# Cross-attention in a decoder layer: a new order of maximum products and turned keys, and softmax denominators inverted by VectorE at full width

**Profiler page.** The page is one execution under the profiler, slowest core; times in us unless marked ns, Lnnn a source line. Parts: engine busy times, 40 slices in busy tenths (PEclk is TensorE's granted clock), DMA queues, the critical chain, the costliest instruction groups (busy, mean ns, idle before and its releaser), DMA issues. The chain is left out here.

```text
span 2966.1 us, 46990 instructions
## 1 busy us (share of the span) xinstructions
PE 2656.2 (90%) x15794; PEld 1573.0 (53%) x15794; DVE 1725.8 (58%) x3045; ACT 1108.8 (37%) x1733; POOL 1794.7 (61%) x695
## 2 busy tenths in 40 slices
PE   7999689999799999999999999999999999999488
PEld 4555366767444545555444545454444544455288
DVE  6888577787455455555555555545555555544276
ACT  3332134444223434434434433434434434344133
POOL 1554458888536566765666666766766566767311
PEclk9999789999879999999999999999999999999699
DMA  3000055656622232223222332223222332220111
GB/s 114 17 22 17 20 164 164 180 164 169 162 52 60 65 73 50 55 55 79 59 55 56 69 68 50 55 56 82 54 55 55 69 68 50 56 62 21 36 38 40
DMA packets 310371, 210.37 MB, mean 71 GB/s; under 512 B 200054, under 2 KB 289354, under 8 KB 310176
## 3 DMA queue, kind: packets, MB, share of 16 engines
q1 hardware_dynamic: 310304, 209.51, 29.4%
HBM read 149.98 MB, written 59.48 MB: 71 GB/s over the span
## 5 line engine op out<-in xcount | busy, mean ns | idle before, releaser
L1596 POOL TENSOR_TENSOR x_acc<-x_acc,x_prob 120x1600 f32<-120x1600 f32 (+1 forms) x320 | 1160.5, 3626 | 330.8 <-ACT x_prob L1614 329.4
L1709 DVE TENSOR_REDUCE x_mx<-x_ring 115x1 f32<-115x480 f32 (+3 forms) x1344 | 823.6, 655 | 563.4 <-PE x_ring L1848 563.1
L1614 ACT ACTIVATE x_prob<-x_scores 120x800 f32<-120x800 f32 (+1 forms) x768 | 619.5, 837 | 723.7 <-PE x_scores L1780 715.5
L1800 PE MATMUL x_context<-x_prob,x_kv 120*64 120x400 f32 (+1 forms) x3072 | 627.9, 531 | 0.0
L1848 PE MATMUL x_ring<-x_kh,x_qm 64*115 64x480 f32 (+3 forms) x1344 | 489.9, 445 | 108.7 <-DVE x_mx L1709 50.3
L1848 PEld LDWEIGHTS x_ring<-x_kh,x_qm 64*115 64x115 f32 (+1 forms) x1344 | 199.2, 176 | 356.8 <-DVE x_mx L1709 312.6
L1596 POOL TENSOR_TENSOR x_acc<-x_prob 121x1600 f32<-121x1600 f32 x32 | 114.3, 3572 | 369.4 <-ACT x_prob L1614 369.4
L1780 PE MATMUL x_scores<-x_qh,x_dh 64*120 64x400 f32 (+1 forms) x1536 | 321.3, 398 | 0.3 <-ACT x_prob L1614 0.3
L1800 PEld LDWEIGHTS x_context<-x_prob,x_kv 120*64 120x64 f32 (+1 forms) x3072 | 191.3, 139 | 244.8 <-issue 181.3
L1780 PE MATMUL x_scores<-x_qh,x_dl 64*120 64x400 f32 (+1 forms) x1536 | 278.8, 344 | 0.0
L1780 PE MATMUL x_scores<-x_ql,x_dh 64*120 64x400 f32 (+1 forms) x1536 | 277.8, 343 | 0.0
(11 more groups left out here) (172 smaller groups left out, 3355.6 us busy)
## 6 DMA issues: line engine op xcount, KB each, us to landing
x_kr<-scratch_kr SPq DMA_DIRECT2D x64, 363.0 KB
x_kd<-scratch_kd SPq DMA_DIRECT2D x64, 332.8 KB
x_rden<-scratch_rden SPq DMA_DIRECT2D x68, 200.0 KB, 3.4
scratch_qh<-q_qsh SPq DMA_DIRECT2D x64, 200.0 KB, 3.8
scratch_ql<-q_qsl SPq DMA_DIRECT2D x64, 200.0 KB, 3.8
x_qm<-scratch_qh SPq DMA_DIRECT2D x64, 200.0 KB, 3.3
x_qh<-scratch_qh SPq DMA_DIRECT2D x64, 200.0 KB, 4.9
x_ql<-scratch_ql SPq DMA_DIRECT2D x64, 200.0 KB, 5.4
```

Of the source, the lines that this page charges most:

```text
L1596: pool.tensor_tensor(acc[0:rows, parity], first, prob[0:rows, c % PR], ALU.add).then_inc(acc_done.sem, 1)
L1614: act.activation(prob[0:rows, c % PR, u * HALF:(u + 1) * HALF].rearrange("p (j s) -> p j s", j=2), psc[0:rows, u, :, 0:BANK], ACT.Exp).the ...
L1709: dve.tensor_reduce(mx[0:block_rows(r), t * MB + r, i:i + 1], ring[0:block_rows(r), bank, 0:b - a], AX.X, ALU.max).then_inc(rg.read[bank], 1)
L1800: mm = pe.matmul(pav[DC * s:DC * s + DC, j, 0:BANK], kv[0:rows, parity, c], prob[0:rows, c % PR, cols], start=c == 0, stop=c == LC - 1)
```

**Timings so far.**

| What | us |
|---|---|
| median of three runs | 2975.4 |
| profiled execution | 2967.93 |
| its span in the trace | 2966.1 |
| TensorE (PE) busy | 2656.2 (90%) |
| VectorE (DVE) busy | 1725.8 (58%) |
| ScalarE (ACT) busy | 1108.8 (37%) |
| GpSimd (POOL) busy | 1794.7 (61%) |
| idle of VectorE before the maximum reductions, nearly all ended by TensorE | 563.4 |
| one slot of the cross-attention, from 1515.66 to 1575.60 | 59.94 |

**Task.**

```python
# x: (32, 100, 256); kv_c: (32, 1444, 64); 16 heads
q_r = ...                                   # queries, 64 wide per head, rotated and absorbed
kv_r = kv_c * cos + rotate_half(kv_c) * sin
scores = einsum('bhsr,blr->bhsl', q_r, kv_r)     # w_kr is absorbed in q_r
attn = softmax(scores, axis=-1)
ctx_c = einsum('bhsl,bld->bhsd', attn, kv_r)
out = x + (ctx_c @ w_kc_kv, all heads) @ Wo.T
```

**Modification.** In the cross-attention: (a) the list of units is ordered anew. A step that had "scores 0, maximum pair, scores 1, maximum pair, context" now has "maximum pair, scores 0, scores 1, maximum pair, context". The first step of a slot has the first maximum pair, which the second step had as its third, and all three dT units, with the output product between the first and the second. ScalarE copies those three before the step's exponentials. (b) The round trip of the denominators through memory is gone. VectorE inverts them where they stand, in four instructions of 128 x 200, two after the maxima of step 6 and two after those of step 8. Both multiplications by the inverses now stand in step 11.

In the stage of queries and keys: GpSimd's longest products and sums are made in two halves, and VectorE's key differences are taken one turn later.

```diff
-        k_terms = sig("k_terms", 3 * GB)
-        k_rotated = sig("k_rotated", GB)
+        k_terms = sig("k_terms", 4 * GB)
+        k_rotated = sig("k_rotated", 2 * GB)
...
-                pool.tensor_tensor(kt1[:], kraw[:, i % 2], cosk[:], ALU.mult).then_inc(k_terms.sem, 1)
+                for part in (slice(0, LC // 2), slice(LC // 2, LC)):
+                    pool.tensor_tensor(kt1[:, part], kraw[:, i % 2, part], cosk[:, part], ALU.mult).then_inc(k_terms.sem, 1)
...
-                pool.tensor_tensor(krot[:, i % 2], kt1[:], kt2[:], ALU.add).then_inc(k_rotated.sem, 1)
+                for part in (slice(0, LC // 2), slice(LC // 2, LC)):
+                    pool.tensor_tensor(krot[:, i % 2, part], kt1[:, part], kt2[:, part], ALU.add).then_inc(k_rotated.sem, 1)
...
-                    if p % 2 == 0 and p > 0:
-                        key_steps(k, p // 2 - 1)
+                    if p % 2 == 1 and p >= 3:
+                        key_steps(k, (p - 3) // 2)
+                    if p == 1 and not is_first(k):
+                        key_steps(k - 1, GB - 1)
...
-        order = []
-        for c in range(LC):
-            if c == 0:
-                order.append([("kT", 2), ("out",), ("context",), ("scores", 0), ("scores", 1), ("dT", 0), ("dT", 1)])
-                continue
-            count = 0 if c == LC - 1 else 3 if c == 1 else 2
-            own = [("scores", 0)]
-            own += next(pairs) if count > 0 else []
-            own += [("scores", 1)]
-            own += [u for _ in range(count - 1) for u in next(pairs)]
-            own += [("dT", 2)] if c == 1 else [("mT",), ("kT", 0), ("kT", 1)] if c == LC - 1 else []
-            own += [("context",)]
-            own += [("den", c - 4)] if c in (4, 5) else []
-            order.append(own)
+        order = [[("kT", 2), ("dT", 0), ("out",), ("dT", 1), ("dT", 2), ("context",), *next(pairs),
+                  ("scores", 0), ("scores", 1)]]
+        for c in range(1, LC):
+            last = c == LC - 1
+            order.append([*([] if last else next(pairs)), ("scores", 0), ("scores", 1),
+                          *([("mT",), ("kT", 0), ("kT", 1)] if last else next(pairs)), ("context",),
+                          *([("den", c - 4)] if c in (4, 5) else [])])
...
-            def invert(n):
-
-                bank, value = rg.place(n, ("den", 1))
-                sp.wait_ge(rg.read[bank], value)
-                sp.dma_start(d["den"]..., dens[0:DC + 1:DC]...)
-                sp.wait_ge(den_stored.sem, den_stored.at(n, 16))
-                sp.dma_start(few[:], d["den"]...)
-                sp.wait_ge(den_inverted.sem, den_inverted.at(n, 1))
-                sp.dma_start(d["rden"]..., few[:])
-                sp.wait_ge(rden_stored.sem, rden_stored.at(n, 16))
-                for s in range(2):
-                    sp.dma_start(rden[DC * s:DC * s + DC]..., d["rden"]....broadcast_to([DC, HALF]))
...
                         if made_at(n, ("kT", 2)):
                             copy_keys(n, 2)
+                            for i in range(3):
+                                copy_steps(n, 1 - parity, i)
...
-            def invert(n):
-
-                dve.wait_ge(den_loaded.sem, den_loaded.at(n, 16))
-                dve.reciprocal(few[:], few[:]).then_inc(den_inverted.sem, 1)
+            def invert(n, j, half):
+
+                bank, value = rg.place(n, ("den", j))
+                dve.wait_ge(rg.read[bank], value)
+                cols = slice(half * (BANK // 2), (half + 1) * (BANK // 2))
+                dve.reciprocal(rden[:, j, cols], dens[:, j, cols]).then_inc(rden_ready.sem, 1)
...
-                    if c == 7:
-                        invert(n)
-                    if c >= LC - 2:
-                        normalise(n, c - (LC - 2))
+                    if c in (6, 8):
+                        invert(n, (c - 6) // 2, 0)
+                        invert(n, (c - 6) // 2, 1)
+                    if c == LC - 1:
+                        for j in range(2):
+                            normalise(n, j)
```

More of the change, by code:

```diff
@@ L924, in load_k @@
             def load_k(k, j):
-                wait(sp, k_terms.sem, k_terms.at(k, 3 * (j - 1)))
+                wait(sp, k_terms.sem, k_terms.at(k, 4 * (j - 1)))
                 rows = d["ctx"][bass.ds(k * GB + j, 1)].rearrange("b l e -> (b l) e")
@@ L1004, in rope_products @@
                 pool.wait_ge(k_loaded[i % 2].sem, k_loaded[i % 2].at(k, 32 * (i // 2 + 1)))
-                wait(pool, k_rotated.sem, k_rotated.at(k, i))
+                wait(pool, k_rotated.sem, k_rotated.at(k, 2 * i))
                 half = DC // 2
-                pool.tensor_tensor(kt1[:], kraw[:, i % 2], cosk[:], ALU.mult).then_inc(k_terms.sem, 1)
+                for part in (slice(0, LC // 2), slice(LC // 2, LC)):
+                    pool.tensor_tensor(kt1[:, part], kraw[:, i % 2, part], cosk[:, part], ALU.mult).then_inc(k_terms.sem, 1)
                 for to, frm in ((slice(0, half), slice(half, DC)), (slice(half, DC), slice(0, half))):
@@ L1012, in rope_sum @@
             def rope_sum(k, i):
-                pool.wait_ge(k_terms.sem, k_terms.at(k, 3 * (i + 1)))
+                pool.wait_ge(k_terms.sem, k_terms.at(k, 4 * (i + 1)))
                 wait(pool, k_stored[i % 2].sem, k_stored[i % 2].at(k, 32 * (i // 2)))
                 wait(pool, k_diffed.sem, k_diffed.at(k, i - 1))
-                pool.tensor_tensor(krot[:, i % 2], kt1[:], kt2[:], ALU.add).then_inc(k_rotated.sem, 1)
+                for part in (slice(0, LC // 2), slice(LC // 2, LC)):
+                    pool.tensor_tensor(krot[:, i % 2, part], kt1[:, part], kt2[:, part], ALU.add).then_inc(k_rotated.sem, 1)
             def slot(k, parity, more):
@@ L1134, in key_steps @@
             def key_steps(k, i):
-                dve.wait_ge(k_rotated.sem, k_rotated.at(k, i + 1))
+                dve.wait_ge(k_rotated.sem, k_rotated.at(k, 2 * i + 2))
                 wait(dve, k_stored[(i + 1) % 2].sem, k_stored[(i + 1) % 2].at(k, 32 * ((i + 1) // 2)))
@@ L1143, in slot @@
                     rotate_outer(k, p)
-                    if p % 2 == 0 and p > 0:
-                        key_steps(k, p // 2 - 1)
+                    if p % 2 == 1 and p >= 3:
+                        key_steps(k, (p - 3) // 2)
+                    if p == 1 and not is_first(k):
+                        key_steps(k - 1, GB - 1)
                     if p == 0 and not is_first(k):
-                        key_steps(k - 1, GB - 1)
                         low_absorbed(k - 1, HP - 2)
@@ L1354, in phase_cross_attention @@
         dens = sb("dens", [P, 2, BANK])
-        few = sb("few", [S, H])
         rden = sb("rden", [P, 2, BANK])
@@ L1414, in phase_cross_attention @@
         max_ready = sig("maxima_ready", 1, 1)
[L1415 to L1419, removed]
+        rden_ready = sig("denominators_inverted", 4, 4)
         ctx_normed = sig("context_normed", 2, 2)
@@ L1513, in load_m @@
                                  ).then_inc(m_loaded.sems[parity], 16)
-            def invert(n):
-                bank, value = rg.place(n, ("den", 1))
-                sp.wait_ge(rg.read[bank], value)
-                sp.dma_start(d["den"].rearrange("(s n) -> s n", s=2), dens[0:DC + 1:DC].rearrange("s j n -> s (j n)")
-                             ).then_inc(den_stored.sem, 16)
-                sp.wait_ge(den_stored.sem, den_stored.at(n, 16))
-                sp.dma_start(few[:], d["den"].rearrange("(a b) -> a b", b=H)).then_inc(den_loaded.sem, 16)
-                sp.wait_ge(den_inverted.sem, den_inverted.at(n, 1))
-                sp.dma_start(d["rden"].rearrange("(a b) -> a b", b=H), few[:]).then_inc(rden_stored.sem, 16)
-                sp.wait_ge(rden_stored.sem, rden_stored.at(n, 16))
-                for s in range(2):
-                    sp.dma_start(rden[DC * s:DC * s + DC].rearrange("e j n -> e (j n)"),
-                                 d["rden"][s * HALF:(s + 1) * HALF].unsqueeze(0).broadcast_to([DC, HALF])
-                                 ).then_inc(rden_loaded.sem, 16)
             def slot(n, parity):
@@ L1545, in slot @@
                     load_kd(n + 2)
-                invert(n)
-                if not last and not is_at(n, B - 2):
                     load_qm(n + 2)
@@ L1567, in _ @@
             store_x2(B - 2, 0)
-            invert(B)
             store_x2(B - 1, 1)
@@ L1656, in slot @@
                             continue
-                        if u[0] == "dT":
-                            copy_steps(n, 1 - parity, u[1])
-                        elif u[0] == "kT" and u[1] < 2:
+                        if u[0] == "kT" and u[1] < 2:
                             copy_keys(n, u[1])
@@ L1681, in low_steps @@
                                   ALU.subtract).then_inc(rg.read[bank], 1)
-            def invert(n):
-                dve.wait_ge(den_loaded.sem, den_loaded.at(n, 16))
-                dve.reciprocal(few[:], few[:]).then_inc(den_inverted.sem, 1)
+            def invert(n, j, half):
```

(9 more changed lines are left out.)

**After the run.** The kernel now needs 3.5% less time.

The changed kernel takes 2870.11 us, the median of four runs (2865.0 to 2881.07); the kernel before, timed in the same rounds, 2974.4 us. The ratio is 0.9653, with a 95% interval of 0.9618 to 0.9688. The profiled execution spans 2863.2 us against 2966.1, 102.9 us less.

What follows compares the result with a forecast made beforehand. TensorE was taken to bound the cross-attention, in a loop with VectorE through the ring's two banks. 5.4 + 2.0 - 2.6 - 0.5 gave 4.3 us a slot, about 140 us over 32 slots: 2835 us, range 2755 to 2910.

Steps and rivals of the forecast that it cites:

- The order: Cross-attention, maximum pair at the step's start: about 0.6 us less in each of nine plain steps, 2 us less in step 1.
- The multiplications together in step 11: Cross-attention: both multiplications by the inverses, 1.64 us each, may hold the output product for 0.5 us.
- The reciprocals: Cross-attention: 1.25 us per 200 columns; two in a row exceed VectorE's slack by about 1.3 us, 2.6 us a slot.
- The removed transfers: Round trip of the denominators through memory: it delayed little, with 10.8 us of waits in the whole span.
- That the stage of queries and keys would be nearly neutral: Stage of queries and keys: the change there was expected to leave the time nearly the same.
- The strongest way to slower: Cross-attention: wide reciprocals collide with GpSimd's additions, 3.5 us each, 14 us a slot, ending near 3150 us; slower 0.10.

**Why the prediction was right on the time and wrong in some of its steps.**

The forecast was 2835 us, with a range of 2755 to 2910; the kernel took 2870. The main cause of the gain is the new order: with nothing but it and the copies by ScalarE that go with it, the kernel took 2783.95 us, a ratio of 0.9381. With both multiplications moved to step 11 as well, and the denominators still inverted by way of memory (the transfers kept), it took 2729.7 us, a ratio of 0.9177. Two things gave back more than half of that gain, one forecast, the other not.

- **The order, forecast at 7.4 us a slot (0.6 in each of nine plain steps, 2.0 in step 1): right in its way, too large in its size.** With it alone, first to last output fell from 1985.3 to 1791.7 us, 193.6 us over 32 slots, or 6.0 a slot. An ordinary plain step fell from 4.23 to 3.67 us. From the maxima of step 2 to those of step 10, eight steps with those of the denominators among them, one slot took 31.15 us instead of 35.20: 4.05 gained where 4.8 was forecast. In the rest of the slot about 2.0 was gained, where the ninth step and step 1 were to give 2.6. The reason was in the main the one given: the first pair is being read during the scores, so TensorE no longer waits 0.21 us to begin the second. But the second pair still takes 0.85 us (1.03 before, 0.47 for the first pair), so the banks are not yet empty when it is asked for.
- **The multiplications together in step 11, forecast to cost 0.5 us a slot: the sign was missed.** The hold itself was sized about right: in the changed kernel TensorE's weight loads wait for the multiplied context 32 times, 10.6 us in all, or 0.3 a slot. What was missed is what leaving step 10 gains. The two do take 5.2 us in a row, but TensorE turns keys and adds context meanwhile. Left in step 10, the first one was held for 3.9 us ahead of the copy of the turned maxima, and the kernel took 2783.95 us; moved into step 11 it took 2729.7. So the move is worth 54 us with the new order and the transfers (51 from first to last output; 61 by the ratios to the kernel before, timed beside each), about 1.6 us a slot.
- **The reciprocals, forecast at 1.25 us each and 2.6 us a slot: held, with a part that was not foreseen.** They take 1.37 us each; with them instead of the transfers, all else in the cross-attention alike, the kernel took 2819.4 us instead of 2729.7, 90 us or 2.8 a slot. The forecast saw why: two in a row exceed VectorE's slack in a step, and TensorE stood 1.29 us behind them. At full granted clock that made a slot of 54.9 us out of 52.5. The rest lies in slots in which the granted clock fell to 0.97 or 0.94 (56.4 to 57.8 us), seven of 28 in the changed kernel and none with the transfers kept. The per-column figure was 5.5 ns; 1369 ns for 200 columns and 243 for 16 make 6.1. The Trainium skill, "VectorE: DVE Perf Modes", section "First, the fixed hardware budget", has the reciprocal as an iterative divide with a repeat count of 8. Read as eight cycles a column, with the 0.96 GHz of its section "Specifications", that would be 1.67 us for 200 columns, an estimate; the measured 1.37 decides.
- **The removed transfers, forecast to have delayed little: held.** The forecast counted 10.8 us of waits and left out another 35.0, in which VectorE waited for the denominators to come back. Both lie in the last two slots, where the pipeline empties. Without the transfers the last slot took 18.1 us instead of 26.1, so dropping them brought about 8 us, once. The kernel that keeps them is the faster one by 90 us.
- **That the stage of queries and keys would be nearly neutral, forecast without a reason: this step failed.** The stage went from 372.0 to 419.7 us. With it left as before, the kernel took 2819.4 us instead of 2870. The change made VectorE's key differences one turn later and GpSimd's products and sums in halves. The later turn puts a key difference, whose two inputs lie in SBUF, just ahead of the normalisation of the next group, at a moment from which GpSimd worked for 13 us without a gap. There it was held for 14.0 us (0.88 when free), and TensorE waited for the normalised rows 55.3 us in all, against 11.0 before. The later turn alone made the stage 412.6 us, GpSimd's halves alone 389.6, where it took 375.8 with neither. Before the change that instruction already took 2.53 us in the mean and 6.35 in six of its 32 executions, and the forecast had not asked what the new place would do to it.
- **The strongest way to slower, reciprocals held by GpSimd for 3.5 us each: did not happen.** (Its own numbers, 14 us a slot less 7.4, make 211 us over 32 slots and end near 3187 us, not 3150.) The timing of all 136 of them, minimum, median and maximum in ns:

```profile
L1660 DVE RECIPROCAL x_rden<-x_dens x136: 1341/1368/1403, 886.2 to 2683.6; 128x200 f32<-128x200 f32 x136
L1668 DVE TENSOR_TENSOR x_ctxn<-x_ctxs,x_rden x68: 553/1630/3984, 903.5 to 2685.1; 128x400 f32<-128x400 f32 x68
```

They never waited, with GpSimd busy beside them; the multiplications, with two inputs in SBUF, spread from 553 to 3984 ns. The Trainium skill, "GPSIMD Engine Reference", section "1. Specifications", names as contending the VectorE instructions with two SBUF inputs or in a two-port mode; these rows agree for the multiplications, with their two inputs.

In sum: about 140 us was forecast for the cross-attention, and it gained 159; nothing was forecast for the query stage, and it lost 48; the stretch between the stages lost 8 more, for a reason that was not looked into, though it is nearly as long (35.7 to 38.9 us against 39.0) in the kernels with the new order whose query stage is unchanged. That the total came so near is in part luck. The order was worth 1.4 us a slot less than forecast and the place of the multiplications 2.1 more, and these two errors nearly cancel; the loss in the query stage was then set against a cross-attention that gained more than was forecast.

How GpSimd comes to have so long a stretch of work just there is argued from the timelines, not shown: VectorE has by then released one more turn of projections, which TensorE and ScalarE go on feeding to GpSimd while VectorE stands. What is shown is that the turn does it, and that the later load of x does not: with the load moved ahead, the difference was still held for 11.3 us and the kernel took 2867.2 us.

**What to carry to other kernels.**

In a ring of two buffers, put the pair of fills first in the step and long work that needs no buffer between the pairs: the same instructions took 4.23 us in one order and 3.67 in the other. Before moving a VectorE instruction with two SBUF inputs, look at what GpSimd does at the new place and what stands behind it in VectorE's queue; its time there can be set by GpSimd's next gap (14.0 us) and not by its size (0.88). A long chain of small transfers with slack costs next to nothing (8 us here, at the last output), and replacing it with work on an engine in the critical loop costs that work's excess over the slack.

**What the runs showed of the hardware.**

- A VectorE instruction with two f32 inputs in SBUF can be passed over by GpSimd for long: with some fourteen GpSimd instructions of about 1 us each following one another, it ended 0.75 us after the last of them, 14.01 us instead of 0.88. It isn't always so. In the kernel before, 25 of the 32 such instructions took 1.4 to 2.6 us; each ended 0.75 us after the end of a GpSimd instruction, and the next one of GpSimd's, which followed without a gap, took about 0.65 us longer (2.48 instead of 1.85, or 1.7 instead of 1.0). What decides between the two is not shown. Splitting GpSimd's instructions into halves did not help: with the halves alone, the longest such wait was 10.4 us, against 6.3 with whole ones.
- A VectorE reciprocal of 128 x 200 f32, with its one input in SBUF, took 1341 to 1403 ns in all 136 executions, with GpSimd's additions running beside it.
- The granted clock in step 1 had been 0.77 before the change; over the whole slot around it it was 0.97 (60.99 us long), and over a slot of the changed kernel at the same place (54.94 us long) it is 1.00. In the query stage it went the other way with the longer waits, from 0.99 to 0.93: after TensorE had idled 7.4 us for the normalised rows, the next 3.3 us have 0.53, near the lower of its two levels (1.2 GHz), and those behind them 1.00, the upper one (2.4 GHz). Part of the 48 us is therefore slower matmuls: TensorE's busy time there rose from 355.4 to 366.8 us for the same 1946 matmuls. The two windows:

```profile
547.18:550.47 3.29, 3.29 (x15) 3.28 (x16) 2.83 (x6) 0.00 (x0) 0.00 (x0) 0.53 0.77 227
550.47:556.05 5.58, 5.58 (x31) 5.32 (x30) 3.88 (x7) 3.81 (x8) 2.23 (x2) 1.00 0.76 206
```
